# Redistributing the scan steps of a fused sequence kernel over its stages, folding a value bias into the outputs, and issuing unread matmuls ahead of TensorE's waits

### What does this kernel compute?

```python
# layer 0: state-space layer, then a GELU MLP
h = softplus(layernorm(x, ln1_w))
delta = softplus(...)                                  # (b, l, d)
dA  = exp(delta[..., None] * A)                        # 16 states n
dBx = (delta * h)[..., None] * Bm[:, :, None, :]
hs = associative_scan(a2*a1, a2*b1 + b2)               # along l
h = h + einsum('bldn,bln->bld', hs, Cm) + h * Dp
m = gelu(layernorm(h, ln2_w) @ W_fc.T) @ W_proj.T
x = layernorm(x + h + m)
# layer 1: causal attention (16 heads of 16), then top-2 of 8 experts
attn = softmax(mask(q @ k.T / 4)) @ v;  x1 = x + attn @ wo.T
y = einsum('bsd,eod->bseo', h2, expert_w);  x = layernorm(x + x1 + combine(y))
# layer 2: full attention with biases; V = x @ Wv.T + bv + lora
out = softmax(Q @ K.T / 4) @ V
x = layernorm(x + out @ Wo.T + bo + lora)
# layer 3: MLP with a sine
x = layernorm(x + relu(q(x @ W1 + b1)) @ W2 + b2)
```

### What was edited?

Three things change. The scan steps stand elsewhere: seven in attention 0, three among the experts' tiles (one in each of the first three token tiles), two between the experts and attention 1 as before, and four in attention 1, one to three slots instead of one to two. In attention 1 the bias of the values is no longer added by VectorE when V leaves PSUM; ScalarE copies V, and the bias is added to the normalised outputs, once per feature. And TensorE issues products of a weight tile with itself, which nobody reads, into the bank that comes next, ahead of six waits in one pass: 9 ahead of attention 0, 4 ahead of attention 1, 6 ahead of the experts, 3 ahead of the GELU MLP, 2 ahead of the sine MLP, 4 ahead of the scan's output.

```diff
-SCANS = (8, 8)
-BEFORE = (0, 2)
+SCAN_A0, SCAN_MOE, SCAN_IN1, SCAN_A1 = (0, 1, 2, 3, 4, 5, 6), (7, 8, 9), (10, 11), (12, 13, 14, 15)
+SLOT_OF = {0: 0, 1: 2, 2: 4, 3: 6, 4: 8, 5: 10, 6: 12, 12: 0, 13: 3, 14: 6, 15: 9}
...
-def scan_step(l, j):
-
-    return l * SCANS[0] + BEFORE[l] + j if j + BEFORE[l] < SCANS[l] else None
...
-                    + lin(f"v{l}_", T, "dve" if l else "act", [(6,), (4,), (5,)]) + slot_uses(l)
+                    + lin(f"v{l}_", T, "act", [(6,), (4,), (5,)]) + slot_uses(l)
...
+            def filler(bank, count):
+
+                for _ in range(count):
+                    pe.matmul(bank, w_fc[:, 0, 0:P], w_fc[:, 0, 0:512], start=True, stop=True)
+
+            def transpose_tok(seq, src, name, ready, idle=0):
...
                     if half == 0:
+                        filler(bank, idle)
                         ready()
...
                 bank = b.wait_free(pe, seq, f"h2{k}")
                 if k == 0:
+                    filler(bank, 4)
                     pe.wait_ge(h2_ready, seq * KD + KD)
...
-                transpose_tok(seq, xn, "mT", lambda: pe.wait_ge(front_ready, seq * T + T))
+                transpose_tok(seq, xn, "mT", lambda: pe.wait_ge(front_ready, seq * T + T), 3)
...
-                    if i == 0 and l:
-                        g.wait_evac(pe, seq, f"v{l}_{T - 1}")
...
+                filler(g.wait_free(pe, seq, f"max{l}_0")[:, 0, :], 4 if l else 9)
                 pe.wait_ge(qk_loaded[0], loads)
...
-                        if scan_step(l, i // 2) is not None:
-                            ssm_row(ssm, scan_step(l, i // 2), "bc"[i % 2])
+                        for n in SCAN_A1 if l else SCAN_A0:
+                            if i in (SLOT_OF[n], SLOT_OF[n] + 1):
+                                ssm_row(ssm, n, "bc"[i - SLOT_OF[n]])
...
-                        transpose_tok(seq, xn, "moeT", lambda: pe.wait_ge(tok_ready, seq * 4 * T + 2 * T))
+                        transpose_tok(seq, xn, "moeT", lambda: pe.wait_ge(tok_ready, seq * 4 * T + 2 * T), 6)
...
                         for t in range(T):
                             for e2 in range(E // 2):
+                                if ssm is not None and t < len(SCAN_MOE) and e2 % 2 == 0:
+                                    ssm_row(ssm, SCAN_MOE[t], "bc"[e2 // 2])
                                 bank = g.wait_free(pe, seq, f"moe{t * E // 2 + e2}")
...
-                transpose_tok(seq, xn, "upT", lambda: pe.wait_ge(tok_ready, prev * 4 * T + 4 * T))
+                transpose_tok(seq, xn, "upT", lambda: pe.wait_ge(tok_ready, prev * 4 * T + 4 * T), 2)
...
-                act.activation(attnT[:, half, :], bank[:, 0, :], ACT.Copy).then_inc(g.evac["a", "act"], 1)
+                if l:
+                    ins = act.activation(attnT[:, half, :], bank[:, 0, :], ACT.Identity, bias=bv_col[:, half:half + 1])
+                else:
+                    ins = act.activation(attnT[:, half, :], bank[:, 0, :], ACT.Copy)
+                ins.then_inc(g.evac["a", "act"], 1)
...
-                if l == 0:
-                    for t in range(T):
-                        bank = g.wait_filled(act, seq, f"v{l}_{t}")
-                        act.activation(v_heads(t), bank[:, 0:D].rearrange("p (h d) -> p h d", d=HD),
-                                       ACT.Copy).then_inc(g.evac["main", "act"], 1)
+                for t in range(T):
+                    bank = g.wait_filled(act, seq, f"v{l}_{t}")
+                    act.activation(v_heads(t), bank[:, 0:D].rearrange("p (h d) -> p h d", d=HD),
+                                   ACT.Copy).then_inc(g.evac["main", "act"], 1)
...
                 if ssm is not None:
-                    ssm_decay(ssm, SCANS[0])
-                    ssm_c_row(ssm, SCANS[0])
+                    for n in SCAN_MOE:
+                        ssm_decay(ssm, n)
+                        ssm_c_row(ssm, n)
+                    ssm_decay(ssm, SCAN_IN1[0])
+                    ssm_c_row(ssm, SCAN_IN1[0])
...
-                if l:
-                    for t in range(T):
-                        bank = g.wait_filled(dve, seq, f"v{l}_{t}")
-                        dve.tensor_tensor(v_heads(t), bank[:, 0:D].rearrange("p (h d) -> p h d", d=HD),
-                                          rowv[:, 0, :].rearrange("p (h d) -> p h d", d=HD), ALU.add).then_inc(g.evac["main", "dve"], 1)
-
...
-                        if i % 2 and scan_step(l, i // 2) is not None:
-                            ssm_drive(ssm, scan_step(l, i // 2))
-                        elif i % 2 == 0 and i and scan_step(l, i // 2 - 1) is not None:
-                            ssm_scan(ssm, scan_step(l, i // 2 - 1))
+                        for n in SCAN_A1 if l else SCAN_A0:
+                            if i == SLOT_OF[n] + 1:
+                                ssm_drive(ssm, n)
+                            elif i == SLOT_OF[n] + 2:
+                                ssm_scan(ssm, n)
...
+                        if ssm is not None and t < len(SCAN_MOE) and e in (2, 6):
+                            (ssm_drive if e == 2 else ssm_scan)(ssm, SCAN_MOE[t])
...
-                for l in range(2):
+                for steps, k in ((SCAN_A0, LN_MOE), (SCAN_MOE, LN_IN1), (SCAN_IN1 + SCAN_A1, LN_UP)):
                     if ssm is not None:
-                        for n in range(SCANS[l]):
-                            ssm_step(ssm, l * SCANS[0] + n)
-                        if l:
+                        for n in steps:
+                            ssm_step(ssm, n)
+                        if k == LN_UP:
                             front(ssm)
-                    for k in ((LN_UP,) if l else (LN_MOE, LN_IN1)):
-                        ln(k)
+                    ln(k)
```

More of the change, by code:

```diff
@@ L170, in build @@
         fvec = sb("fvec", [P, 4, KF])
-        rowv = sb("rowv", [P, 3, D])
+        rowv = sb("rowv", [P, 2, D])
         a_neg = sb("a_neg", [P, KD, NS])
@@ L181, in build @@
         neghalf = sb("neghalf", [P, T])
+        bv_col = sb("bv_col", [P, KD])
         expert_no = sb("expert_no", [P, E])
@@ L405, in _ @@
             load(w_down[:], tiled("w_down"))
-            for k, n in enumerate(("bv", "bo", "b2")):
+            for k, n in enumerate(("bo", "b2")):
                 load(rowv[:, k, :], a[n].partition_broadcast(P))
+            with nc.allow_non_contiguous_dma(reason="256 numbers, loaded once"):
+                load(bv_col[:], a["bv"].rearrange("(k p) -> p k", p=P))
             def exchange(at):
@@ L467, in _ @@
         def _(pe):
-            def transpose_tok(seq, src, name, ready):
+            def filler(bank, count):
+                for _ in range(count):
+                    pe.matmul(bank, w_fc[:, 0, 0:P], w_fc[:, 0, 0:512], start=True, stop=True)
+            def transpose_tok(seq, src, name, ready, idle=0):
                 for half in range(KD):
@@ L681, in main @@
                     if l and ssm is not None:
-                        ssm_row(ssm, SCANS[0], "b")
-                        ssm_row(ssm, SCANS[0], "c")
+                        ssm_row(ssm, SCAN_IN1[0], "b")
+                        ssm_row(ssm, SCAN_IN1[0], "c")
                     transpose_tok(seq, src, f"in{l}_", lambda: pe.wait_ge(tok_ready, seq * 4 * T + (3 if l else 1) * T))
                     if l and ssm is not None:
-                        ssm_row(ssm, SCANS[0] + 1, "b")
+                        ssm_row(ssm, SCAN_IN1[1], "b")
                     g.wait_evac(pe, seq, f"in{l}_{KD - 1}")
@@ L695, in main @@
                         if l and half == 0 and ssm is not None:
-                            ssm_row(ssm, SCANS[0] + 1, "c")
+                            ssm_row(ssm, SCAN_IN1[1], "c")
                     token_out(seq, f"v{l}_", w["v"], fT)
@@ L816, in attention @@
                 if l and ssm is not None:
-                    ssm_decay(ssm, SCANS[0] + 1)
+                    ssm_decay(ssm, SCAN_IN1[1])
                 for half in range(KD):
@@ L832, in attention @@
                     if l and half == 0 and ssm is not None:
-                        ssm_c_row(ssm, SCANS[0] + 1)
-                if l == 0:
-                    for t in range(T):
-                        bank = g.wait_filled(act, seq, f"v{l}_{t}")
-                        act.activation(v_heads(t), bank[:, 0:D].rearrange("p (h d) -> p h d", d=HD),
-                                       ACT.Copy).then_inc(g.evac["main", "act"], 1)
+                        ssm_c_row(ssm, SCAN_IN1[1])
+                for t in range(T):
+                    bank = g.wait_filled(act, seq, f"v{l}_{t}")
+                    act.activation(v_heads(t), bank[:, 0:D].rearrange("p (h d) -> p h d", d=HD),
+                                   ACT.Copy).then_inc(g.evac["main", "act"], 1)
                 def maxima_out(gr):
@@ L860, in attention @@
                     if ssm is not None:
-                        if i % 2 and scan_step(l, i // 2) is not None:
-                            ssm_decay(ssm, scan_step(l, i // 2))
```

(16 more changed lines are left out.)

### Where does the old version spend its time?

How to read it: one execution, slowest core, us unless ns; L and a number is a source line. 1 busy time by engine, 2 the same in 40 slices (tenths; PEclk the granted TensorE clock), 3 DMA queues, 4 the chain that set the end, 5 groups by cost and what they waited for, 6 DMA issues and landing times.

```text
span 5825.2 us, 66505 instructions
## 1 busy us (share of the span) xinstructions
PE 4282.4 (74%) x18960; PEld 2111.2 (36%) x18960; DVE 3782.2 (65%) x6552; ACT 2291.6 (39%) x3333; POOL 1653.8 (28%) x1275
## 2 busy tenths in 40 slices
PE   2477677787777777777777777877777776777877
PEld 0233424343243443434333243433434333343343
DVE  5476676666767576775666767566675757756545
ACT  2234434343443434433354343434424344333423
POOL 5342331323323132330423313233231423304200
PEclk9888889898898978888898898988879889887988
DMA  2100111101111001111101111011110011111011
GB/s 66 36 23 15 37 33 41 33 5 37 38 37 33 21 21 38 37 33 37 34 8 37 37 38 33 5 37 38 37 33 27 23 30 37 33 37 37 1 37 37
DMA packets 96602, 183.44 MB, mean 31 GB/s; under 512 B 11504, under 2 KB 83120, under 8 KB 83648
## 3 DMA queue, kind: packets, MB, share of 16 engines
q1 hardware_dynamic: 96192, 178.45, 11.2%
HBM read 118.11 MB, written 58.72 MB: 30 GB/s over the span
## 4 chain that ended last, share of the span: by engine, by line
PE 37%; DVE 21%; issue 16%; POOL 9%; ACT 7%; DMA 7%; SPq 3%; DVEq 1%; ACTq 0%; POOLq 0%
PE ps_u L499 7%; PE ps_u L723 7%; DVE mx L1138 7%; POOL cs L1416 4%; PE ps_u L482 3%; DMA qkT<-scratch 3%; PE ps_o L482 3%; PE ps_u L609 3%; POOL acc L1420 3%; PE ps_u L587 3%; ACT wide L858 2%; DMA scratch<-wide 2%; DVE state L1031 2%; PE ps_u L475 2%; SPq L419 2%
## 5 line engine op out<-in xcount | busy, mean ns | idle before, releaser
L1138 DVE TENSOR_REDUCE mx<-ps_u 128x2 f32<-128x1024 f32 (+3 forms) x1024 | 1001.1, 1015 | 295.9 <-PE ps_u L590 151.5
L858 ACT ACTIVATE wide<-ps_u 128x1024 f32<-128x1024 f32 (+3 forms) x1024 | 851.9, 864 | 637.0 <-PE ps_u L609 336.6
L1416 POOL TENSOR_TENSOR cs<-state,c_row 128x512 f32<-128x512 f32 x480 | 716.3, 1492 | 1023.1 <-ACT c_row L785 870.0
L587 PE MATMUL ps_u<-qkT 96*128 96x512 bf16 (+3 forms) x2048 | 699.7, 425 | 306.1 <-DMA qkT<-scratch 236.6
L1031 DVE TENSOR_TENSOR_SCAN state<-decay,drive 128x512 f32<-128x512 f32 x512 | 705.9, 1410 | 151.4 <-POOL cs L1416 117.0
L1420 POOL TENSOR_TENSOR acc<-acc,cs 128x512 f32<-128x512 f32 x480 | 703.8, 1466 | 70.2 <-POOL cs L1416 64.4
L609 PE MATMUL ps_u<-qkT 99*128 99x512 bf16 (+3 forms) x2048 | 609.1, 378 | 132.6 <-DMA qkT<-m_rows 90.6
L630 PE MATMUL ps_o<-wide,v_strip 128*32 128x512 f32 (+3 forms) x4096 | 486.1, 548 | 10.6 <-ACT wide L858 10.6
L1395 POOL TENSOR_SCALAR ve<-mv 128x4 f32<-128x4 f32 x80 | 18.9, 237 | 1617.2 <-DVE mv L1042 1617.2
L587 PEld LDWEIGHTS ps_u<-qkT 96*128 96x128 bf16 x2048 | 203.7, 112 | 690.7 <-issue 286.6
L723 PE MATMUL ps_u<-w_exp,fT 128*128 128x512 f32 x832 | 396.9, 630 | 0.0
(11 more groups left out here) (202 smaller groups left out, 6460.3 us busy)
## 6 DMA issues: line engine op xcount, KB each, us to landing
qkT<-scratch SPq DMA_DIRECT2D x384, 256.0 KB, 4.8
scratch<-wide SPq DMA_DIRECT2D x128, 384.0 KB, 4.8
x_tok<-in_x SPq DMA_DIRECT2D x16, 512.0 KB, 3.4
out<-base SPq DMA_DIRECT2D x16, 512.0 KB, 3.0
qkT<-m_rows SPq DMA_DIRECT2D x384, 4.0 KB
w_exp<-in_w_exp SPq DMA_DIRECT2D x1, 2048.0 KB
w_fc<-in_w_fc SPq DMA_DIRECT2D x1, 1024.0 KB
w_proj<-in_w_proj SPq DMA_DIRECT2D x1, 1024.0 KB
```

The lines of the kernel that those rows point to most:

```text
L587: mm = pe.matmul(bank[:, j, 0:n], qT[0:KQK, h, qt * P:(qt + 1) * P], kT[0:KQK, h, 0:n], start=True, stop=bool(l))
L858: act.activation(prob[i % 2][:, u, :, 0:n], bank[:, :, 0:n], ACT.Exp, scale=QK_SCALE).then_inc(g.evac["main", "act"], 1)
L1138: dve.tensor_reduce(mx[:, qt, h:h + 2], bank[:, :, 0:n], AX.X, ALU.max).then_inc(g.evac["main", "dve"], 1)
L1416: pool.tensor_tensor(dst, state[half][:], c_row[n % 2][:], ALU.mult).then_inc(state_used, 1)
```

### How fast was the old version?

| what | value |
| --- | --- |
| median of 3 runs | 5822.3 us (5814.39 to 5822.99) |
| profiled execution | 5827.03 us, its span 5825.2 us |
| TensorE busy, mean granted clock | 4282.4 us (74%), 0.865 of full |
| VectorE busy | 3782.2 us (65%) |
| ScalarE busy | 2291.6 us (39%) |
| GpSimd busy | 1653.8 us (28%) |
| chain that ended last | TensorE 37%, VectorE 21%, issue 16%, GpSimd 9%, ScalarE 7%, DMA 7% |

### What happened to the run time?

The kernel now needs 1.2% more time.

The changed kernel takes 5897.78 us (median of 4 runs, 5892.07 to 5899.13), the kernel before 5822.65 us on the same chip. The ratio is 1.0115, with a 95% interval of 1.0095 to 1.0134: 1.2% slower, where 3% faster was forecast.

The account below looks back on a forecast made before the run. VectorE was taken to bound attention 1's middle, GpSimd the attentions' ends, TensorE the experts; -11 - 4 + 9 - 9.5 + 3 = -12.5 us per sequence, times 15 about -190 us, gave 5635 us, between 5540 and 5770.

Parts of the forecast that it names:

- forecast sum of -12.5 us per sequence: All terms together: -11 - 4 + 9 - 9.5 + 3 = -12.5 us per sequence, times 15 about -190 us.
- attention 1, put at -11: Attention 1: two steps fewer save about 6 us of VectorE, and the end's 5.2 us wait for GpSimd goes.
- the fillers, put at -6.5 net: Six waits: fillers keep TensorE's clock up, giving back 9.5 us; those without a wait to hide in cost about 3 us.
- The steps among the experts cost 9 us: Experts: TensorE is the limit and stalls as C's row awaits VectorE's read of B's; 9 us more per sequence.
- the forecast 3 us for both attentions: Attention heads: full clock from the fillers gives back 3 us, part of the 9.5 us.
- won 1.8 us, not 4: Experts' head, which ran at clock 0.50: full clock from the fillers gives back 4 us, part of the 9.5 us.
- a gain of 2.5 us was forecast: GELU MLP, first product of 3.31 us: full clock from the fillers gives back 2.5 us, part of the 9.5 us.
- Attention 0's end gains 4 us.: End of attention 0, where GpSimd sets the pace: one scan step fewer saves an estimated 4 us.
- The value bias is worth nothing.: Value bias in attention 1: it lies beside the exchange through DRAM, so moving it gains nothing.
- The strongest way to slower: Fillers at half clock, 1.7 us each, outlast waits by some 15 us per sequence: +9, or 5960 us; slower 0.09.

### Why was the prediction wrong?

The main cause of the slowdown is one matmul in the wrong place. The change puts three scan steps among the experts' products, where TensorE was busy 29.8 of 30.7 us, and issues each step's row of C ahead of the tile's third product, while VectorE still has to read the row of B from the same PSUM bank. TensorE stands 6.8 us per pass of the loop for that, the products behind the longer waits (2.46 us) run part of the way at 1.2 GHz (granted clock 0.89 in the stage, 0.94 before), and the experts take 43.05 us instead of 30.62. With the row issued one product later and nothing else altered, the kernel took 5782.4 us instead of 5897.8: 115 us, more than the whole loss of 75 (as ratios to the kernel before, 0.9916 and 1.0115). The second cause is three fillers ahead of the GELU MLP that begin only when its wait has ended: without them alone the kernel took 5836.5 us, 61 us less (ratio 1.0003). The forecast sum of -12.5 us per sequence missed most in two terms: attention 1, put at -11, gave about -0.6 (its middle +1.9, its end -3.1, the stage behind that +0.5), and the fillers, put at -6.5 net, gave nothing in the old schedule.

Point by point:

- *The steps among the experts cost 9 us, since TensorE waits for VectorE each time.* Right in mechanism, too small: 12.4 us by the median pass, 11.5 by the mean. Beside the 6.8 us of waits TensorE is busy 4.3 us longer (34.0 against 29.7), partly with the row products themselves and partly at the lower clock, which the forecast left out. VectorE, which the forecast took to be short of time (9.1 us free for 12.6), did not bound the stage: it got 9.1 us more work and was busy 29.9 of 43.3 us. With the steps moved and no filler in the kernel the stage took 41.25 us, 10.6 more than before; with the fillers 43.05. The last 1.8 us are not explained: with only the fillers at the GELU MLP taken out, which leaves this stage's program as it is, it took 41.67.

- *The fillers keep the clock up and give back 9.5 us, for 3 us of cost.* This step failed. They do raise the clock (0.865 to 0.903 over the profiled span), but with the scan steps left in their old places all 28 fillers changed the time by a ratio of 0.9989, with 1.0001 inside the interval. Each place has to be read by itself:
  - Ahead of attention 0 nine fillers run 7.89 us in the wait and TensorE is on full clock at once, but the stage up to the last row maximum shortened by only 0.3 us (0.6 by the mean). VectorE was busy some 46 of these 51 us in both kernels, and TensorE idle 12.9 us in both: VectorE's reductions set the pace, not TensorE's clock. Nothing like the forecast 3 us for both attentions was there to win.
  - Ahead of attention 1 four fillers end 5.66 us before the data arrives, and the clock is back at 0.50 for the first 12 us of the row maxima.
  - Ahead of the experts the six fillers won 1.8 us, not 4.
  - At the GELU MLP a gain of 2.5 us was forecast and 3.7 us were lost. The forecast took it that a filler placed ahead of a wait runs during the wait. It runs when its own bank is free; here that bank comes free from VectorE behind the very norm that is waited for, so TensorE waited 4.27 us with the fillers and 4.28 without.

- *Attention 1 gains 11 us: 6 in its middle, 5.2 at its end.* The end gave 3.1 us. The wait did not go, it fell from 5.2 to 2.0 us, and four fillers of 3.7 us placed in front of it then stood on the path: the stage behind took 10.2 us with them, 8.8 with the moved steps and no fillers. The middle gave nothing: 60.3 us against 58.4. Two steps were counted as about 6 us. In the stretch up to the last row maximum the kernel before has five pairs of drives and four pairs of scans, and the changed kernel three of each, which is 5.1 us less work. Against that VectorE's small instructions that split the maxima grew by 2.4 us (one of 128x16 numbers takes 0.17 us, or 1.13 to 1.20 at the same time as a GpSimd instruction), and its idle time grew from 3.0 to 6.9 us, most of it waits for TensorE, whose clock there was 0.79 against 0.82 (medians of the passes). These are readings of the two traces; no run took one of them away.

- *Attention 0's end gains 4 us.* It gained 6.7 in every kernel with seven steps there, and nothing where eight were left. GpSimd's chain of multiply and add was the limit, as forecast, and the size was too small.

- *The value bias is worth nothing.* The stage that holds it took 23.53 us before and 23.46 after. No run took it out alone, so this is read from the stage's length.

- *The strongest way to slower: fillers at half clock outlast their waits by 15 us.* The total went its way, but not for that reason. Only the fillers at the GELU MLP ran at about half clock (5.49 us for six matmuls, 0.92 each, against 0.44 to 0.47 in the five other places).

With the three losses out (the row of C later, no fillers ahead of the GELU MLP and the scan's output) the kernel took 5734.0 us, 1.7% faster than before. So the direction of the forecast was there to be had, but the change as made did not have it, and 5635 us would have been too low even then.

The Trainium skill, in "TensorE: Matmul & The Clock Gate", section "HAM oscillation — how this bites in real kernels", tells of kernels whose waits throw TensorE back to its lower clock, so that the next products run slow. The trace agrees: products behind waits of 2.46 us took 2.79 and 3.21 us, where they took 1.88 behind a wait of 0.74; behind one of 1.86 us they still ran at full clock (3.60 us for two).

The Trainium skill's page "GPSIMD Engine Reference", section "Specifications", lists GpSimd's SBUF interfaces as shared with VectorE. The trace fits this for a few small instructions, as these rows of the kernel before show (VectorE's, then GpSimd's in the same moment); others of the same shape take 0.17 us. That the shared interface is the cause was not tested by a run.

```profile
2783.40 1.13 DVE L1150 CAST m_cols<-mrest 128x16 bf16<-128x16 f32 x1
```

```profile
2783.20 1.29 POOL L1420 TENSOR_TENSOR acc<-acc,cs 128x512 f32<-128x512 f32 x1
```

### What carries over to other kernels?

Before a small product is slipped into a saturated in-order engine, find the reader of its bank in the other engine's program, and put it at least one long product further back, so that the reader is done when it is issued; the place decides more than the work. A filler ahead of a wait fills it only if the filler's own operands and bank come free earlier than what is waited for, which the trace says by the idle time in front of the filler itself; and when another part of the same change removes a wait, its filler must go too. Judge a higher granted clock by the stage's length, since a stage paced by another engine gives nothing back for it.

### What did the runs show of the hardware that was not expected?

In the experts' stage two waits of 2.46 us, 12 us apart, were each followed by products of four matmuls that took 2.71 to 3.21 us instead of 1.88, although TensorE had been dense for most of the time between them. A first wait of 1.86 us had cost no clock. And four fillers that end 5.66 us before the real work leave the clock no better than none: the first 12 us of attention 1's row maxima ran at 0.50 both before and after.
